# Landmark attention interleaved with the later blocks, kernel 2 kept in device memory

## What was changed

The barrier between the second and the third stage goes. Lanes 0 and 2 run landmark attention, eight sequences each; lanes 1 and 3 run the other blocks on sequences 0 to 13, each as soon as its landmark attention has been issued, and wait for its last write. When lanes 0 and 2 are done they run the other blocks on sequences 14 and 15. The first stage stays, on four lanes, but writes kernel_2 to device memory, eight heads at a time; the second reads it back four heads at a time into two buffers, the next but one ahead. The buffers of landmark attention now lie in the same SBUF as those of the other blocks (`work`, `q_turn`, `k_turn`, `c_values`), and all weights are loaded at the start of the kernel. The arithmetic is unchanged, and the functions of the other blocks too.

```diff
+A_LANES, B_LANES = (0, 2), (1, 3)
...
-def interleave(programs, stagger):
-    left = [[programs[n], n * stagger] for n in range(len(programs))]
+def interleave(programs, starts):
+    left = [list(entry) for entry in zip(programs, starts)]
...
+        a_of = {lane: list(range(n, n_seq, len(A_LANES))) for n, lane in enumerate(A_LANES)}
+        late = min(len(A_LANES), n_seq)
+        b_of = {lane: list(range(n, n_seq - late, len(B_LANES))) for n, lane in enumerate(B_LANES)}
+        for n, lane in enumerate(A_LANES[:late]):
+            b_of[lane] = [n_seq - late + n]
...
+        kern2_dram = nc.dram_tensor("kern2", [n_seq, P, HEADS_A, P], F32, kind="Internal").ap()
...
-            kern2 = sb(a, "kern2", [P, n_seq * HEADS_A, P])
+        kern_buf = [[t[:, 2 * n:2 * n + 2, :].rearrange("p c t -> p (c t)").rearrange("p (j m) -> p j m", j=4) for n in range(2)]
+                    for t in k_turn]
...
         # pool_kern2
+                    if stored[lane].count:
+                        pool.wait_ge(*stored[lane].all())
                     for h in range(2):
-                            pool.tensor_tensor(kern2[:, h0:h0 + 4, :], exps[h], bc(small[lane][:, 16 * h + 12:16 * h + 16], P),
+                        pool.tensor_tensor(kern_buf[lane][h], exps[h], bc(small[lane][:, 16 * h + 12:16 * h + 16], P),
                                            ALU.mult).then_inc(*did(f"pool.kern{h}"))
+                    sp.wait_ge(*at("pool.kern1"))
+                    sp.dma_start(kern2_dram[b, :, 4 * g:4 * g + 8, :], k_turn[lane][:, :, :].rearrange("p c t -> p (c t)").rearrange(
+                        "p (j m) -> p j m", j=8)).then_inc(*stored[lane].one())
...
+        def load_kern2(lane, b, g):
+            a, first = g % 2, 2 * (g // 2)
+            heads = kern2_dram[b, :, 8 * a:8 * a + 8, :].rearrange("p (k j) m -> p k j m", k=2)
+            sp.dma_start(kern_buf[lane][g % 2].rearrange("p (k j) m -> p k j m", k=2),
+                         heads[:, :, first:first + 2, :]).then_inc(*kern_in[lane][g % 2].one())
...
         # pe_nystrom
-                        kern = lambda j: kern2[:, HEADS_A * b + head_of(g, j), :]
+                    kern = lambda j: kern_buf[lane][g % 2][:, j, :]
...
+                    pe.wait_ge(*kern_in[lane][g % 2].all())
                     for j in range(4):
                         mm = pe.transpose(b1[:, j * P:(j + 1) * P], kern(j), ident[:, :])
...
+                    after = (b, g + 2) if g < QUADS - 2 else (a_of[lane][n + 1], g + 2 - QUADS) if b != a_of[lane][-1] else None
+                    if after:
+                        sp.wait_ge(*at("pe.row"))
+                        load_kern2(lane, *after)
...
         # dve_nystrom, behind a sequence's last write
+                    if g == QUADS - 1:
+                        a_done[b] = at("dve.written")
...
-            interleave([(pe_nystrom(n), dve_nystrom(n), act_nystrom(n), pool_nystrom(n)) for n in range(min(LANES, n_seq))], 6)
-        nc.all_engine_barrier()
...
         # pe_, act_, dve_ and pool_sequences
-            for b in range(lane, n_seq, LANES):
+            for b in b_of[lane]:
+                while b not in a_done:
+                    yield
...
         # dve_sequences
+                dve.wait_ge(*a_done[b])
...
+        def pe_lane(lane):
+            if lane in a_of:
+                yield from pe_nystrom(lane)
+            yield from pe_sequences(lane)
...
-        interleave([(pe_sequences(n), dve_sequences(n), act_sequences(n), pool_sequences(n)) for n in range(min(LANES, n_seq))], 3)
+        interleave([(pe_lane(n), dve_lane(n), act_lane(n), pool_lane(n)) for n in range(LANES)], (0, 0, 12, 0))
```

More of the change, by code:

```diff
@@ new lines, in bass_four_blocks @@
+        stats, moments, deviation, rstd = (raw[n].rearrange("p r m -> p (r m)")[:, 0:n_tiles * w].rearrange(
+            "p (t s) -> p t s", s=w) for n, w in enumerate((6, 2, 1, 1)))
+        root_scale = 1.0 / math.sqrt(math.sqrt(HD_A))
+        ident_load, a_load = Loads(nc, top, "load_ident"), Loads(nc, top, "load_a")
+        sp.dma_start(ident[:, :], io["ident"]).then_inc(*ident_load.one())
+        x_load = []
+        for g in range(0, n_tiles, TG):
+            x_load.append(Loads(nc, top, f"load_x{g}"))
+            sp.dma_start(stream[:, g:g + TG, :], x_dram[:, g:g + TG, :]).then_inc(*x_load[-1].one())
@@ L672, in bass_four_blocks @@
+        for dst, src in ((wq[:, :], "a_wq"), (wk[:, :], "a_wk"), (wv[:, :], "a_wv"), (bq[:, :], "a_bq"),
+                         (bk[:, :], "a_bk"), (bv[:, :], "a_bv"), (pick[:, :], "pick")):
+            sp.dma_start(dst, io[src]).then_inc(*a_load.one())
         x_in = [Loads(nc, top, f"load_x_lane{n}") for n in range(LANES)]
@@ L675, in bass_four_blocks @@
         cd_load = Loads(nc, top, "load_cd")
-        for n in range(min(LANES, n_seq)):
-            sp.dma_start(x_buf[n][:, :, :], x_dram[:, TPS * n:TPS * n + TPS, :]).then_inc(*x_in[n].one())
+        for lane, b in ((lane, b_of[lane][0]) for lane in range(LANES) if b_of[lane]):
+            sp.dma_start(x_buf[lane][:, :, :], x_dram[:, TPS * b:TPS * b + TPS, :]).then_inc(*x_in[lane].one())
         sp.dma_start(band[:, :], io["b_band"]).then_inc(*b_load[0].one())
@@ new lines, in bass_four_blocks @@
+        dve.memset(eps[:, :], LN_EPS).then_inc(*norm_step())
+        for k, g in enumerate(range(0, n_tiles, TG)):
+            tiles, group = range(g, g + TG), slice(g, g + TG)
+            dve.wait_ge(*x_load[k].all())
+            for t in tiles:
+                mark = dve.bn_stats(stats[:, t, :], stream[:, t, :])
+            mark.then_inc(*norm_step())
+            dve.wait_ge(norm_dve, n_norm[0])
+            for t in tiles:
+                mark = dve.bn_aggr(moments[:, t, :], stats[:, t, :])
+            mark.then_inc(*norm_step())
+            act.wait_ge(norm_dve, n_norm[0])
+            act.activation(deviation[:, group, 0], moments[:, group, 1], ACT.Sqrt, bias=eps[:, 0:1]).then_inc(norm_act, 1)
+            dve.wait_ge(norm_act, k + 1)
+            dve.reciprocal(rstd[:, group, 0], deviation[:, group, 0]).then_inc(*norm_step())
+            dve.wait_ge(norm_dve, n_norm[0])
+            for t in tiles:
+                mark = dve.tensor_scalar(stream[:, t, :], stream[:, t, :], moments[:, t, 0:1], rstd[:, t, :],
+                                         ALU.subtract, ALU.mult)
+            mark.then_inc(*norm_step())
@@ new lines, in bass_four_blocks @@
+        dve.wait_ge(*a_load.all())
+        dve.tensor_scalar(bq[:, :], bq[:, :], root_scale, None, ALU.mult)
+        dve.tensor_scalar(bk[:, :], bk[:, :], root_scale, None, ALU.mult).then_inc(*norm_step())
+        pe.wait_ge(*ident_load.all())
+        pe.wait_ge(norm_dve, n_norm[0])
+        act.wait_ge(norm_dve, n_norm[0])
+        act.preload_act_table_set(LOG_AND_EXP)
+        pool.wait_ge(*a_load.all())
+        pool.wait_ge(norm_dve, n_norm[0])
+        one = Signals(nc, top, "kern2")
@@ new lines, in bass_four_blocks, with pe_kern2 @@
+        stored = [Loads(nc, top, f"store_kern2_lane{n}") for n in range(LANES)]
+        colmax_done = []
+        def pe_kern2(lane):
+            did, at = one.of(lane)
+            b0 = psum[:, 2 * lane, :]
+            apart = state[lane][:, :, 0:P]
+            exps = (turn[lane][:, 0:4 * P].rearrange("p (j m) -> p j m", j=4), raw[lane][:, 4:8, :])
+            for b in range(lane, n_seq, LANES):
+                if b >= LANES:
+                    pe.wait_ge(*at("dve.colmax1"))
+                for i in range(TPS):
+                    mm = pe.transpose(b0[:, i * P:(i + 1) * P], stream[:, TPS * b + i, :], ident[:, :])
+                mm.then_inc(*did("pe.turned"))
+                yield
+                yield
+                pe.wait_ge(*at("dve.summed"))
+                pe.matmul(b0[:, 0:P], wq[:, :], raw[lane][:, 0, :], start=True, stop=True)
+                pe.matmul(b0[:, P:2 * P], wk[:, :], raw[lane][:, 0, :], start=True, stop=True).then_inc(*did("pe.projected"))
+                yield
+                for g in range(0, QUADS, 2):
+                    if g == 0:
+                        pe.wait_ge(*at("act.k_lm"))
+                        pe.wait_ge(*at("pool.apart"))
+                    for h in range(2):
+                        if g:
+                            pe.wait_ge(*at(f"dve.colmax{h}"))
+                        rows = slice(32 * (g + h), 32 * (g + h) + 32)
+                        pe.matmul(psum[:, 2 * lane + h, :], q_lm[lane][rows, :], apart[rows, :, :], start=True,
+                                  stop=True).then_inc(*did(f"pe.scored{h}"))
+                    yield
+                    yield
+                    for h in range(2):
+                        pe.wait_ge(*at(f"dve.inv{h}"))
+                        inv = small[lane][:, 16 * h + 12:16 * h + 16]
+                        for j in range(4):
+                            mm = pe.matmul(psum[32 * j:32 * j + 32, 2 * lane + h, 0:P], bc(inv[:, j], 32), exps[h][:, j, :],
```

(179 more changed lines are left out.)

795 lines of the change are left out of this document (289 added, 506 removed).

## The program it belongs to

```python
seg = l // NUM_LANDMARKS                       # l = 256, 128 landmarks, 16 heads of 8
Q_lm = Q.reshape(b, h, NUM_LANDMARKS, seg, d).mean(axis=-2)
K_lm = K.reshape(b, h, NUM_LANDMARKS, seg, d).mean(axis=-2)
kernel_1 = softmax(einsum('bhld,bhmd->bhlm', Q, K_lm))
kernel_2 = softmax(einsum('bhmd,bhnd->bhmn', Q_lm, K_lm))
kernel_3 = softmax(einsum('bhmd,bhld->bhml', Q_lm, K))
# _iterative_inv: six iterations, started from kernel_2^T / max(column sums over ALL sequences and heads)
X = (kernel_1 @ _iterative_inv(kernel_2)) @ (kernel_3 @ V)
```

## The kernel as it stood

| | before |
|---|---|
| time, median of 3 runs | 3525.76 us (3521.71 to 3526.41) |
| the profiled execution | 3507.38 us, span 3506.0 us |
| TensorE (PE) busy | 2876.1 us, 82% |
| VectorE (DVE) busy | 2199.3 us, 63% |
| ScalarE (ACT) busy | 1789.0 us, 51% |
| GpSimd (POOL) busy | 1317.6 us, 38% |
| DMA | 15.83 MB, mean 5 GB/s |

### Its profile

How to read it: one execution, slowest core, us unless ns; L and a number is a source line. 1 busy time by engine, 2 the same in 40 slices (tenths; PEclk the granted TensorE clock), 3 DMA queues, 4 the chain that set the end, 5 groups by cost and what they waited for, 6 DMA issues and landing times.

```text
span 3506.0 us, 58694 instructions
## 1 busy us (share of the span) xinstructions
PE 2876.1 (82%) x21827; PEld 2249.4 (64%) x21827; DVE 2199.3 (63%) x7008; ACT 1789.0 (51%) x4471; POOL 1317.6 (38%) x1400
## 2 busy tenths in 40 slices
PE   4779999999999999956878957788768778587886
PEld 2358888888888888844656545575446565365654
DVE  4346666666666666646656775567766567755676
ACT  4644544544454445434555645655546556356564
POOL 2434433433343343428261044721182520547110
PEclk9579999999999999977988868998879898798997
DMA  1000000000000000020000000000000000000000
GB/s 28 1 1 1 2 1 1 1 2 1 1 1 2 1 1 1 1 69 1 1 1 1 1 13 1 1 1 1 7 7 1 1 1 1 12 1 1 1 1 7
DMA packets 18909, 15.83 MB, mean 5 GB/s; under 512 B 2880, under 2 KB 17344, under 8 KB 18624
## 3 DMA queue, kind: packets, MB, share of 16 engines
q1 hardware_dynamic: 18624, 12.07, 1.2%
HBM read 9.97 MB, written 2.10 MB: 3 GB/s over the span
## 4 chain that ended last, share of the span: by engine, by line
PE 23%; POOL 11%; DVE 10%; ACT 9%; DMA 1%; issue 1%; SPq 0%; POOLq 0%; DVEq 0%
ACT work L910 4%; PE psum L1162 3%; POOL work L996 3%; PE psum L857 3%; POOL work L1000 3%; DVE work L784 3%; ACT work L1196 2%; PE psum L1154 2%; PE psum L1170 2%; POOL work L989 2%; POOL work L990 2%; PE psum L859 1%; PE psum L812 1%; PE psum L1043 1%; PE psum L848 1%
## 5 line engine op out<-in xcount | busy, mean ns | idle before, releaser
L626 POOL TENSOR_TENSOR a_turn<-a_turn,a_raw 128x544 f32<-128x544 f32 (+1 forms) x384 | 441.8, 1161 | 806.1 <-DVE a_raw L559 806.0
L410 PE MATMUL psum<-a_state 128*128 128x136 f32 x3072 | 414.3, 287 | 0.5 <-DVE a_state L565 0.5
L415 PE MATMUL psum<-a_raw 128*128 128x136 f32 x3072 | 406.1, 283 | 5.8 <-DVE a_raw L559 5.8
L410 PEld LDWEIGHTS psum<-a_state 128*128 128x128 f32 x3072 | 381.9, 194 | 29.8 <-issue 28.8
L415 PEld LDWEIGHTS psum<-a_raw 128*128 128x128 f32 x3072 | 374.3, 191 | 39.4 <-issue 28.2
L498 ACT ACTIVATE a_turn<-a_state 128x544 f32<-128x544 f32 (+1 forms) x320 | 182.0, 580 | 353.2 <-DVE a_state L565 351.7
L559 DVE SCALAR_TENSOR_TENSOR a_raw<-a_state,psum 128x544 f32<-128x544 f32 x384 | 275.1, 719 | 113.9 <-PE psum L410 109.8
L728 POOL TENSOR_TENSOR small<-small,minus_half 128x2 f32<-128x2 f32 x144 | 99.7, 694 | 641.7 <-DVE small L722 640.8
L565 DVE SCALAR_TENSOR_TENSOR a_state<-psum,a_turn 128x544 f32<-128x544 f32 x320 | 229.9, 722 | 115.9 <-PE psum L415 68.2
L1196 ACT ACTIVATE work<-work,small 128x128 f32<-128x128 f32 (+1 forms) x512 | 190.7, 445 | 174.4 <-DVE small L1227 174.4
L910 ACT ACTIVATE work<-work,small 128x128 f32<-128x128 f32 (+1 forms) x512 | 218.2, 510 | 106.2 <-DVE small L958 106.2
(11 more groups left out here) (244 smaller groups left out, 6712.3 us busy)
## 6 DMA issues: line engine op xcount, KB each, us to landing
stream<-in_x SPq DMA_DIRECT2D x4, 512.0 KB, 6.2
x<-in_x SPq DMA_DIRECT2D x16, 128.0 KB, 2.2
out<-x SPq DMA_DIRECT2D x16, 128.0 KB, 1.8
b_wqkv<-in_b_wqkv SPq DMA_DIRECT2D x2, 768.0 KB, 5.4
f_w<-in_f_w SPq DMA_DIRECT2D x2, 341.0 KB, 6.1
b_rope<-in_b_rope SPq DMA_DIRECT2D x2, 256.0 KB, 4.3
b_wo<-in_b_wo SPq DMA_DIRECT2D x2, 256.0 KB, 5.9
d_w<-in_d_w SPq DMA_DIRECT2D x2, 256.0 KB, 2.8
```

The lines of the kernel that those rows point to most:

```text
L410: mm = pe.matmul(out_of(j), st[:, j, 0:P], st[:, j, :], start=True, stop=True)
L415: mm = pe.matmul(out_of(j), diff[:, j, 0:P], diff[:, j, :], start=True, stop=True)
L626: pool.tensor_tensor(lin[:, :, columns], part[:, :, columns], diff[:, :, columns], ALU.subtract).then_inc(*did("pool.lin"))
```

## A guess before measuring

The prediction took TensorE to bound the landmark stage. First stage 230 us, stores and first read back 15, two landmark lanes alone 250, mixed rounds 2650 and tail 195 made 3340 us, 8 times in 10 between 3180 and 3510.

## Measured

Run time went up by 4.0%.

The changed kernel takes 3664.99 us, median of 4 runs (3656.80 to 3673.45), against 3524.68 us before (3521.71 to 3526.41): a ratio of 1.0399, with a 95% interval of 1.0368 to 1.043. It is slower by 140 us, on the other side of the forecast.

The account below looks back on a forecast made before the run.

Parts of the forecast that it names:

- the ends: Rounds before and after the mixed ones: about 105 with two landmark lanes alone, 50 with the last two sequences alone.
- The step that failed: Mixed rounds: TensorE work of 1.57 us for two landmark lanes plus 1.7 us for two others, 3.5 us a round.
- the 93%: TensorE's busy share assumed in a mixed round, making it 3.5 us.
- the rotary products would hurt less with two lanes: Other blocks: only two lanes ask GpSimd for the 1.27 us products at once; TensorE runs other lanes' matmuls meanwhile.
- The way to the other side that was named: In-order engines make mixed rounds the plain mean, 3.79 us; rotary or norm delays inversion on GpSimd; 3560 us; slower: 0.12.
- the 756 rounds forecast as mixed: Rounds with two landmark lanes and two lanes of the other blocks: 3.5 us each, 2650 us together.
- the lead-in: Two landmark lanes alone after the first stage: about 105 rounds at 2.4 us, 250 us.
- the tail: The last two sequences of the other blocks alone: 50 rounds at 3.9 us, 195 us.
- the first stage: Start of the kernel: 230 us, and some 15 us for the stores and the first read back.

## Afterwards

### Why the prediction was wrong

**The main cause.** The mixed rounds, one step each of two landmark lanes and two lanes of the other blocks, left TensorE idle about as long as the same turns had done before, so nothing paid for the ends. They took 2834 us, of which TensorE was idle 2834 - 2387.78 = 446 us. By the count of turns they hold 1398 of the 1584 landmark turns and 1410 of the 1728 turns of the other blocks; these shares of the two stages before, 1343 and 1931 us, make an estimate of 2761 us, with TensorE idle some 430 us. Of the 73 us more, 16 us are idle time and 57 us a longer busy time over the same matmuls. A mixed round took 4.02 us. To break even it had to be 4.02 - 140 / 705 = 3.82 us, and the prediction counted on 3.5 us. What kept the gaps open are the landmark steps on the other engines: with the landmark lanes' matmuls kept and all their ScalarE, VectorE and GpSimd work taken out, the round took 3.46 us (373.5 us for a sequence of 108 rounds, instead of 434 us). The 0.56 us between are those steps, standing in the same in-order queues as the other blocks' steps, and the waits that follow: TensorE was idle 0.62 us a round instead of 0.29 us, and busy 3.40 us instead of 3.17 us with the same matmuls, at a granted clock of 0.92 instead of 0.97.

**The step that failed.** The prediction took a mixed round as TensorE's work, 1.57 + 1.7 = 3.27 us, at 93% busy, since TensorE would have the other lanes' matmuls to run while one lane waits. The work was near enough: 1834.78 us in the 2171 us of five sequences, 540 rounds, 3.40 us a round. The overlap was not: TensorE was busy 85%. No row was given for the 93%; the nearest is the landmark stage, where four lanes of one program ran at 95% (1269.54 of 1343 us). Before the change, every lane of the landmark stage asked the same small steps of every engine, and TensorE stood idle before the inversion's products for 6.3 us in the whole kernel. In the mixed rounds it stood idle before them for 81 us, and for another 35 us while two landmark lanes ran alone, although the VectorE step itself stayed at 718 ns. The matmuls alone, without those dependences, did reach 92% busy, and the round the 3.5 us that was predicted. A smaller slip of the sum: it cut the landmark stage at 230 and 1530 us and so took its round as 3.14 us; from 206 to 1549 us it was 3.24 us.

**Why two lanes of the other blocks do not cost half of four.** A landmark-free run of the same rounds, two lanes at the other blocks, took 353 us a sequence, 3.27 us a round; four such lanes took 4.38 us a round in the kernel before. In that run TensorE stood idle for 550 of 1764 us, longest before transposes that wait for ScalarE's exponentials (103 and 102 us) and for GpSimd's rotary work (84 us). That fits with four lanes that had filled one another's gaps, in the old third stage as in the landmark stage, and with a change that broke up two groups that overlapped well; this reading is argued, not tested by itself. The granted clock was only 0.70 in that run, so how much of its 3.27 us would be left at a full clock is open.

**That the rotary products would hurt less with two lanes** did not hold. With GpSimd's rotary work narrowed, the changed kernel fell by 170 us and the kernel before by 172 us, one run each: over 16 sequences the cost of a sequence is about the same, whether four lanes ask for it together or two.

**The way to the other side that was named**, mixed rounds at the plain mean of the two kinds, 3.79 us, and the ends as pure loss, pointed to the right place and was still too mild: 4.02 us. Its reason, the inversion held back on GpSimd, explains a part only. With the inversion's GpSimd subtraction left out the changed kernel fell by 111 us and the kernel before by 70 us, so by this estimate about 40 us are due to the meeting. The rest of the 0.56 us a round was not split between ScalarE and VectorE, nor between occupied engines and waits; this stays open.

**More landmark turns** do not help: with two a round the mixed round rose to 5.92 us and the kernel to 3791 us.

**The ends.** Two landmark lanes alone took 234 us for 99 rounds (2.36 us each, 2.4 predicted). Those rounds hold 186 of the 1584 landmark turns, for which four lanes had needed some 158 us. Of the 756 rounds forecast as mixed the last 51 had four lanes at the other blocks, 220 us; the 163 us after them had at most three lanes, TensorE 65% busy and the clock at 0.73. These 383 us hold 318 of the 1728 turns of the other blocks, some 355 us before. Against this the change saved the 24 us at the start of the old third stage in which TensorE waited for the weights. So by these estimates the kernel lost 76 us in the lead-in, 73 us in the mixed rounds and 28 us at the end, and gained 24 us, 153 us together, where the two profiled executions differ by 151 us. The lead-in, the tail (163 us, 195 predicted) and the first stage (206 us, 245 allowed) came out under the forecast; the 756 rounds taken as mixed, forecast as 2650 us, took 2834 + 220 = 3054 us and alone carried the sum off. The kernel 2 that goes through memory cost nothing that shows: transfers of 256 KB land in 2.9 us and TensorE's list of waits in the mixed stretch names none of them.

The Trainium skill, "PSUM — Partial Sum Buffer", section "Engine vs sequencer instructions", says that the queues of ScalarE, VectorE and GpSimd are strictly first in, first out. This case's trace agrees: in a 12 us stretch GpSimd ran a landmark subtraction of 1.34 us between one lane's rotary products and its sums, and neither passed the other.

The Trainium skill, "Perfetto Trace Analysis", section "Optimization Strategy", says that in kernels whose most-contended engine changes from one regime to the next, performance may be improved by interleaving the regimes. This case does not meet that condition by its busy shares: TensorE was the busiest engine in both stages, at 95% and at 77%, with VectorE at 64% and 65%. Interleaved they became one regime at 85%, and the kernel 4% slower.

### What to carry to other kernels

A busy share read in a stage of equal lanes is not a share that a mix will reach; before pairing two stages, see whether different engines are the busiest in them (here TensorE was in both), and ask what each costs a round with half of its lanes, since the round need not halve with them (4.38 us with four lanes, 3.27 us with two, at a granted clock of 0.86 and 0.70). Count for the mixed round not only the engine that bounds one stage, but every in-order queue that both kinds of lane go through. And the ends of such a schedule, where one kind of lane has not started or has run out, are paid in full: the overlap in the middle has to earn them first.

### What the runs showed of the hardware

TensorE's granted clock was higher where it was kept busy, also with work of no use. With two lanes of the other blocks alone, TensorE 69% busy, the granted clock was 0.70, near the middle between its levels of 1.2 and 2.4 GHz as shares (0.50 and 1.00); with the landmark matmuls in the gaps, TensorE 92% busy, it was 0.97. The same transposes of causal attention, by the groups of the two runs, first without and then with those matmuls:

```profile
L1187 PE MATMUL psum<-ident,work 128*128 128x128 f32 x480 | 116.8, 402 | 107.1 <-ACT work L1221 102.4
```

```profile
L1188 PE MATMUL psum<-ident,work 128*128 128x128 f32 x480 | 83.0, 288 | 29.9 <-ACT work L1222 20.7
```

402 ns fell to 288 ns, and the idle time before them from 107 to 30 us. That fits with so much added work costing only 21 us a sequence; how much of it the clock gave back was not measured by itself.
